# Merged power and sum products, later projection weights and interleaved T·V products in a gated delta-rule layer

## The edit

Three things are done. The powers and the running sums of a level lie side by side in `ES` (zeros, powers, sums), and at levels 1 to 3 one 128-wide matmul per head and chunk multiplies both by the transposed power; at those levels VectorE writes powers and sums in one addition, in which the powers get zeros added; ScalarE copies the transposed powers alone (at level 1 also the powers), and a level starts only when the sums of the level before are there. The T·V products leave `s_first` and are issued one head at a time between the matmuls of level 0 (first chunk) and level 3 (second chunk), so `s_first` comes behind these levels; the transposes of the next tile's normalized input go from behind level 5 to in front of level 4. The projection weights `wp` are no longer loaded in one transfer at the start but in eight, four each at the start of GpSimd's periods 1 and 2.

```diff
-        EE = [sb(f"EE{i}", [128, 2, 4, 64], BF16) for i in range(2)]
-        St = [sb(f"St{i}", [128, 4, 64], BF16) for i in range(2)]
+        ES = [sb(f"ES{i}", [128, 4, 192], BF16) for i in range(2)]
+        E1 = [sb(f"E1_{i}", [128, 4, 64], BF16) for i in range(2)]
...
+            def t_v(s, c, h):
+                cr = slice(c * 64, (c + 1) * 64)
+                e.matmul(out=SB[cr, h * 64:(h + 1) * 64], lhsT=TT[s % 2][cr, (h % 2) * 2 + h // 2, :],
+                         rhs=Vk[s % 2][cr, h * 64:(h + 1) * 64], start=(h == 0), stop=False,
+                         skip_group_check=True)
+
+            def p_level(q, k, s=-1, sc=0):
+                width = slice(64 if k < 4 else 128, 128 if k == 0 else 192)
+                at = slice(width.start - 64, width.stop - 64)
+                for h in range(4):
+                    for c in range(2):
+                        cr = slice(c * 64, (c + 1) * 64)
+                        i = e.matmul(out=PA[cr, h * 128 + at.start:h * 128 + at.stop], lhsT=E1[k % 2][cr, h, :],
+                                     rhs=ES[k % 2][cr, h, width], start=True, stop=True)
+                    if k in (0, 3) and live(s):
+                        t_v(s, sc, h)
+                if k > 0:
+                    i.then_inc(s_levS, 1)
                 if k < 5:
                     for h in range(4):
                         for c in range(2):
                             cr = slice(c * 64, (c + 1) * 64)
-                            if k < 4:
-                                e.matmul(out=PB[cr, h * 64:(h + 1) * 64], lhsT=ee[cr, 1, h, :], rhs=ee[cr, 0, h, :],
-                                         start=True, stop=True)
-                        for c in range(2):
-                            cr = slice(c * 64, (c + 1) * 64)
-                            i = e.matmul(out=PB[cr, 256 + h * 64:256 + (h + 1) * 64], lhsT=ee[cr, 0, h, :],
-                                         rhs=ee[cr, 1, h, :], start=True, stop=True)
+                            i = e.matmul(out=PB[cr, h * 128:h * 128 + 64], lhsT=powers(k)[cr, h, :],
+                                         rhs=E1[k % 2][cr, h, :], start=True, stop=True)
                     i.then_inc(s_levE, 1)
-                if k > 0:
-                    if k == 1:
-                        e.wait_ge(s_S0, q + 1)
-                    else:
-                        e.wait_ge(s_St, 5 * q + k - 1)
-                    for h in range(4):
-                        for c in range(2):
-                            cr = slice(c * 64, (c + 1) * 64)
-                            i = e.matmul(out=PA[cr, h * 64:(h + 1) * 64], lhsT=ee[cr, 1, h, :],
-                                         rhs=St[(k - 1) % 2][cr, h, :], start=True, stop=True)
-                    i.then_inc(s_levS, 1)
...
             def s_first(s, c):
-                for h in range(4):
-                    e.matmul(out=SB[cr, h * 64:(h + 1) * 64], lhsT=TT[s % 2][cr, (h % 2) * 2 + h // 2, :],
-                             rhs=Vk[s % 2][cr, h * 64:(h + 1) * 64], start=(h == 0), stop=False,
-                             skip_group_check=True)
...
+                if live(q):
+                    e.wait_ge(s_EE, 6 * q + 1)
+                    p_level(q, 0, s, 0)
...
+                if live(s):
                     s_first(s, 0)
-                if live(q):
-                    e.wait_ge(s_EE, 6 * q + 1)
-                    p_level(q, 0)
...
+                if live(q):
+                    e.wait_ge(s_EE, 6 * q + 4)
+                    e.wait_ge(s_St, 5 * q + 2)
+                    p_level(q, 3, s, 1)
...
+                if live(s):
                     s_first(s, 1)
-                if live(q):
-                    e.wait_ge(s_EE, 6 * q + 4)
-                    p_level(q, 3)
...
-                if live(q):
-                    e.wait_ge(s_EE, 6 * q + 5)
-                    p_level(q, 4)
-                if live(w):
-                    token_major("wp1", w, og, wp, 1)
-                if live(q):
-                    e.wait_ge(s_EE, 6 * q + 6)
-                    p_level(q, 5)
                 if live(n1):
                     e.wait_ge(s_z, upto(a))
                     e.wait_ge(s_hb["1"], upto(n1))
                     transposes("1", n1)
+                if live(q):
+                    e.wait_ge(s_EE, 6 * q + 5)
+                    e.wait_ge(s_St, 5 * q + 3)
+                    p_level(q, 4)
+                if live(w):
+                    token_major("wp1", w, og, wp, 1)
+                if live(q):
+                    e.wait_ge(s_EE, 6 * q + 6)
+                    e.wait_ge(s_St, 5 * q + 4)
+                    p_level(q, 5)
...
             def s_level(q, k):
                 e.wait_ge(s_levS, 5 * q + k)
-                e.tensor_tensor(out=(TT[q % 2] if k == 5 else St[k % 2])[:, :, :], in0=PA[:, 0:256],
-                                in1=St[(k - 1) % 2][:, :, :], op=Alu.add).then_inc(s_St, 1)
+                if k == 5:
+                    i = e.tensor_tensor(out=TT[q % 2][:, :, :], in0=PP8[:, 0:4, 64:128], in1=sums(k), op=Alu.add)
+                elif k == 4:
+                    i = e.tensor_tensor(out=sums(k + 1), in0=PP8[:, 0:4, 64:128], in1=sums(k), op=Alu.add)
+                else:
+                    i = e.tensor_tensor(
+                        out=ES[(k + 1) % 2][:, :, 64:192].rearrange("q h (t i) -> q h t i", t=2),
+                        in0=PP8[:, 0:4, :].rearrange("q h (t i) -> q h t i", t=2),
+                        in1=ES[k % 2][:, :, :].rearrange("q h (t i) -> q h t i", t=3)[:, :, 0:3:2, :], op=Alu.add)
+                i.then_inc(s_St, 1)
...
             def ee_of(q, k):
                 e.wait_ge(s_levE, 6 * q + k + 1)
...
                 else:
-                    if k == 2:
-                        e.wait_ge(s_S0, upto(q))
-                    e.activation(out=EE[k % 2][:, :, :, :], in_=PB[:, :], func=Act.Copy).then_inc(s_EE, 1)
+                    if k == 1:
+                        i = e.activation(out=powers(1), in_=PP8[:, 0:4, 0:64], func=Act.Copy)
+                    i = e.activation(out=E1[k % 2][:, :, :], in_=PP8[:, 4:8, 0:64], func=Act.Copy)
+                i.then_inc(s_EE, 1)
...
-            for name, dst, done in [("wbgT", wbg, ldkv), ("wkvT", wkv, ldkv), ("wqT", wq, ldq), ("wgT", wg, ldg),
-                                    ("wpT", wp, ldp)]:
+            for name, dst, done in [("wbgT", wbg, ldkv), ("wkvT", wkv, ldkv), ("wqT", wq, ldq), ("wgT", wg, ldg)]:
                 e.dma_start(out=dst[:, :], in_=dr[name][:, :]).then_inc(done, 16)
...
             for p in PERIODS:
                 a, n1, q, s, w = p, p + 1, p - 1, p - 2, p - 3
+                if p in (1, 2):
+                    for cb in range(4 * p - 4, 4 * p):
+                        e.dma_start(out=wp[:, cb * C:(cb + 1) * C], in_=dr["wpT"][:, cb * C:(cb + 1) * C]).then_inc(ldp, 16)
```

More of the change, by code:

```diff
@@ L127, in build_program @@
         PPr = PP[:, :].rearrange("q (r w) -> q r w", r=2)
+        PP8 = PP[:, :].rearrange("q (m w) -> q m w", m=8)
         wf = sb("wf", [128, 8 * C], BF16)
@@ L276, in hh, with powers, sums @@
             return ap.unsqueeze(2).broadcast_to((128, 4, 64))
+        def powers(k):
+            return ES[k % 2][:, :, 64:128]
+        def sums(k):
+            return ES[k % 2][:, :, 128:192]
         def over_heads(ap):
@@ L375, in p_e0 @@
                         cr = slice(c * 64, (c + 1) * 64)
-                        i = e.matmul(out=PB[cr, h * 64:(h + 1) * 64], lhsT=EE[0][cr, 0, h, :], rhs=id2[cr, :],
+                        i = e.matmul(out=PB[cr, h * 64:(h + 1) * 64], lhsT=powers(0)[cr, h, :], rhs=id2[cr, :],
                                      start=True, stop=True)
                 i.then_inc(s_levE, 1)
-            def p_level(q, k):
-                ee = EE[k % 2]
+            def t_v(s, c, h):
[15 more added lines that the diff above has]
+                    i.then_inc(s_levS, 1)
                 if k < 5:
@@ L488, in pe_program @@
                     e.wait_ge(s_qt, upto(s))
-                    s_first(s, 0)
                 if live(q):
                     e.wait_ge(s_EE, 6 * q + 1)
-                    p_level(q, 0)
+                    p_level(q, 0, s, 0)
+                elif live(s):
+                    for h in range(4):
+                        t_v(s, 0, h)
+                if live(s):
+                    s_first(s, 0)
                 if live(a):
@@ L504, in pe_program @@
                     e.wait_ge(s_EE, 6 * q + 2)
+                    e.wait_ge(s_S0, upto(q))
                     p_level(q, 1)
@@ L511, in pe_program @@
                     e.wait_ge(s_EE, 6 * q + 3)
+                    e.wait_ge(s_St, 5 * q + 1)
                     p_level(q, 2)
@@ L514, in pe_program @@
                     if w == 0:
-                        e.wait_ge(ldp, 16)
+                        e.wait_ge(ldp, 128)
                     e.wait_ge(s_og, 2 * (w + 1))
@@ L520, in pe_program @@
                     e.wait_ge(s_S32, 2 * s + 1)
```

(36 more changed lines are left out.)

## What the kernel has to compute

```python
x = x + 0.5 * ffn(layernorm(x))          # ffn: h @ (W + low-rank).T + b
x = x + attn(layernorm(x))
x = x + 0.5 * ffn(layernorm(x))

def attn(x):                             # 16 query heads, 4 key/value heads, D = 64
    q, k, v = conv4(x @ Wq.T), conv4(x @ Wk.T), conv4(x @ Wv.T)
    beta = sigmoid(x @ Wbeta.T + b_beta)
    gk = -exp(A_log) * softplus(x @ Wgk.T + dt_bias)
    g = silu(x @ Wgate.T)
    q, k = l2norm(q), l2norm(k)
    for t in range(T):                   # state S: 64 x 64 per head
        S = S * exp(gk[t])
        S = S + beta[t] * outer(k[t], v[t] - k[t] @ S)
        o[t] = q[t] @ S / 8
    return (rmsnorm(o) * rms_w * g) @ Wproj.T
```

## The kernel as it stood

| what | value |
|---|---|
| median of 3 runs | 2136.66 us (2135.65 to 2137.32) |
| profiled execution's own time | 2133.37 us |
| its span on the slowest core | 2131.6 us |
| TensorE busy (matmul) | 1986.0 us, 93% |
| VectorE busy | 1420.2 us, 67% |
| GpSimd busy | 1325.5 us, 62% |
| ScalarE busy | 1157.1 us, 54% |
| chain that ended last | TensorE 85%, issue 4%, DMA 4%, VectorE 2% |
| TensorE's wait for the first taps and others (L331) | 22.5 us in total, longest 17.1 us |
| TensorE's wait for the first residual half (L643) | 14.0 us, 42 times, longest 0.3 us |
| TensorE busy, 1000 to 1031 us | 30.14 of 31.00 us |
| TensorE busy, 40 to 75 us; DMA share there | 11.61 of 35.00 us; 0.94 |

### Profiler output for the unedited kernel

The page is one execution under the profiler, slowest core; times in us unless marked ns, Lnnn a source line. Parts: engine busy times, 40 slices in busy tenths (PEclk is TensorE's granted clock), DMA queues, the critical chain, the costliest instruction groups (busy, mean ns, idle before and its releaser), DMA issues.

```text
span 2131.6 us, 88723 instructions; the slowest of 8 cores (2121.4 to 2131.6 us)
## 1 busy us (share of the span) xinstructions
PE 1986.0 (93%) x32220; PEld 1434.4 (67%) x32532; DVE 1420.2 (67%) x4042; ACT 1157.1 (54%) x2178; POOL 1325.5 (62%) x1741
## 2 busy tenths in 40 slices
PE   4589999999999999999999999999999999999985
PEld 1566777777677677777767767777776676677752
DVE  5257666766766776676676677667767667666753
ACT  0355555555655555565555555556555555555541
POOL 2256666667666666666766666666676666666553
PEclk9799999999999999999999999999999999999997
DMA  9411211221221221122122122112212212211210
GB/s 208 95 41 54 72 51 59 73 61 50 71 71 48 63 72 57 52 73 67 44 71 71 48 63 72 58 53 72 67 45 70 72 50 61 72 58 52 63 37 30
DMA packets 84264, 136.91 MB, mean 64 GB/s; under 512 B 16490, under 2 KB 65642, under 8 KB 83328
## 3 DMA queue, kind: packets, MB, share of 16 engines
q1 hardware_dynamic: 81888, 123.42, 19.7%
q0 software_dynamic: 1088, 7.67, 2.2%
q10 hardware_dynamic: 864, 0.13, 0.0%
HBM read 53.80 MB, written 33.55 MB: 41 GB/s over the span
## 4 chain that ended last, share of the span: by engine, by line
PE 85%; issue 4%; DMA 4%; SPq 2%; DVE 2%; ACT 1%; POOL 1%; ACTq 0%; DVEq 0%; POOLq 0%
PE D L308 28%; PE D L317 26%; PE D L331 5%; PE TR L338 4%; DMA taps<-raw 3%; PE PP L387 3%; PE PP L402 2%; PE O L439 2%; PE PP L391 2%; PE O L467 2%; SPq L1135 1%; PE SB L431 1%; PE SB L435 1%; DMA brow<-ffn_b 1%; PE SB L447 1%
## 5 line engine op out<-in xcount | busy, mean ns | idle before, releaser
L308 PE MATMUL D<-wf,hT 128*128 128x512 bf16 x1861 | 451.8, 385 | 26.2 <-issue 19.5
L308 PEld LDWEIGHTS D<-wf,hT 128*128 128x128 bf16 x2048 | 186.8, 99 | 201.3 <-issue 15.9
L1019 POOL TENSOR_SCALAR rs<-mv 128x1 f32<-128x1 f32 x192 | 43.4, 226 | 429.2 <-DVE mv L637 429.2
L878 ACT ACTIVATE hb<-xr,rs 128x1024 bf16<-128x1024 f32 x192 | 237.6, 1238 | 105.2 <-POOL rs L1025 104.7
L317 PE MATMUL D<-hT,wq 128*128 128x128 bf16 x4096 | 255.9, 222 | 0.0
L912 ACT ACTIVATE EE<-PP 128x512 bf16<-128x512 f32 x256 | 152.4, 595 | 189.7 <-PE PP L391 170.9
L317 PE MATMUL D<-hT,wg 128*128 128x128 bf16 x4096 | 250.1, 219 | 2.8 <-DVE gate L656 2.8
L317 PEld LDWEIGHTS D<-hT,wg 128*128 128x128 bf16 x4096 | 230.4, 98 | 32.0 <-issue 26.4
L308 PE MATMUL D<-wp,og 128*128 128x512 bf16 x899 | 215.7, 380 | 28.5 <-issue 14.5
L317 PEld LDWEIGHTS D<-hT,wq 128*128 128x128 bf16 x4096 | 237.1, 99 | 2.6
L883 ACT ACTIVATE hT<-TR 128x1024 bf16<-128x1024 bf16 x128 | 131.1, 1024 | 188.1 <-PE TR L338 188.1
(11 more groups left out here) (165 smaller groups left out, 4477.0 us busy)
## 6 DMA issues: line engine op xcount, KB each, us to landing
xr<-x SPq DMA_DIRECT2D x64, 512.0 KB, 4.0
out<-xr SPq DMA_DIRECT2D x64, 512.0 KB, 3.0
taps<-raw SPq DMA_DIRECT2D x384, 65.5 KB, 2.0
taps<-raw SPq DMA_DIRECT2D x384, 65.4 KB, 2.1
xr<-ffn_WT SPq DMA_DIRECT2D x5, 512.0 KB, 11.1
wq<-wqT POOLq DMA_DIRECT2D x1, 2048.0 KB, 28.4
wg<-wgT POOLq DMA_DIRECT2D x1, 2048.0 KB, 39.7
wp<-wpT POOLq DMA_DIRECT2D x1, 2048.0 KB, 52.1
```

What stands on the lines that cost most here:

```text
L308: i = e.matmul(out=D[b][:, :], lhsT=act_T[:, cb, :], rhs=w[:, cb * C + nh * 512: cb * C + (nh + 1) * 512], start=(cb == 0), stop=(cb == 7))
L878: e.activation(out=hb[k][:, :], in_=xr[n % XB][:, :], func=Act.Identity, scale=rs[k][:, 1:2], bias=rs[k][:, 2:3]).then_inc(s_hb[k], 1)
```

## Expected

TensorE's matmul order and number were taken to bound the steady state, transfers the first 75 us. Of 26 us over 64 tiles 13 remain, plus 6 at the start: 19 us, about 2117 us, 8 in 10 between 2095 and 2137.

## On the chip

The kernel now needs 0.85% less time.

The changed kernel takes 2119.5 us (median of the runs) against 2136.2 us before: a ratio of 0.9915, 95% interval 0.9898 to 0.9931. In some runs one die ran at a lower clock; ratios and the medians given for experiments leave those out. The time lies close to the 2117 us forecast; most of the forecast's reasons did not hold.

A forecast was written before the change was run, and what follows sets the result against it.

The forecast's parts named there:

- spreading the T·V products between pairs saves 0.12 us twice: At levels 0 and 3: the four T·V products, 0.24 us standing alone, cost half when spread between pairs on other rows.
- merging saves 0.06 us at each of levels 1 to 3: Power and sum products merged at levels 1 to 3: matmuls fall from 24 to 16, columns unchanged, 0.06 us saved each.
- VectorE's chain after level 3 takes half of the gain: After level 3 VectorE makes U, level 3's sum and the bank-freeing residual; half the gain goes, 13 us remain.
- the later projection weights gain 12 us and 6 us are given back: At the start, moving the weights away gives 12 us; eight transfers in periods 1 and 2 delay taps, costing some 6.
- The sum: Whole kernel: 13 us from the tiles plus 6 us from the start make 19 us, about 2117 us.
- The way to the other side: Each period gains a new 0.6 us wait on VectorE's wider additions: 38 us less 32, about 2143 us; slower 0.11.

## Afterwards

### Why the prediction was right in its number and wrong in most of its reasons

The main cause of the 17 us is the order of TensorE's instructions, in two moves that pay only together: s_first behind levels 0 and 3 in place of ahead of them, and the transposes in front of level 4. The kernel before with nothing changed but these two moves took 2121.3 us (ratio 0.9933, 0.9920 to 0.9946), the full change 2119.5 us (0.9915, 0.9898 to 0.9931). With the first move and the interleaving, but not the second, it took 2135.6 us (0.9999), with the second alone 2136.7 us (1.0008).

- **First move: s_first behind levels 0 and 3.** It makes a tile 0.21 and 0.11 us shorter at the two places. TensorE's products have three shapes, by the part of the array that they use: T·V and the levels are 64×64, the state products of s_first and the convolutions 128×64, the dense products, the transposes and the output products of s_first 128×128. From start to start, the two output products lead to the next product in 0.23 us where it is 128×128 too and in 0.32 us where it is 64×64 or 128×64, and the sixteen products of level 0 take 0.37 us to a 128×128 product and 0.27 us to T·V. So a change of shape costs about 0.1 us. At level 0 the stream went 128×128, 64×64, 128×64, 128×128, 64×64, 128×128; now T·V stands next to the level, and of five changes three are left. At level 3 a convolution of 128×64 follows in place of the last 128×128, and of five changes four are left. Two changes and one, at 0.1 us, are the 0.21 and 0.11 us. The Trainium skill, "TensorEngine Tiling (Array Packing)", section Key Properties, says that changing the tiling mode drains TensorE. The trace agrees in so far as a change costs time, these 0.1 us.
- **Second move: the transposes in front of level 4.** On VectorE three things stand in a row behind s_first: U (what the state update is made from), the sum of level 3 and the residual that frees a PSUM bank, on which the second half of the output projection waits. The kernel before already waited there, about 0.18 us in most tiles. With s_first behind level 3, U comes later, the wait grows to about 0.40 us, and the stretch from the state update of the second chunk to the second half of the query projection grows from 3.36 to 3.68 us, as much as the first move saves. The eight transposes are work that needs none of this, and in front of level 4 they fill the wait: the stretch falls to 3.40 us. Alone they take it from 3.36 to 3.40 us, since they end the wait of 0.18 us and bring two changes of shape, about 0.2 us by estimate. In the changed kernel with the transposes put back TensorE waited 0.52 us a tile, and the kernel took 2143.0 us.

Now the steps of the prediction:

- **That spreading the T·V products between pairs saves 0.12 us twice.** Wrong in its mechanism. In one piece behind the level they made every stretch exactly as long, and the kernel took 2116.8 us. The 0.24 us read for them before were not a cost of standing together: in one piece behind the level the four still took 0.22 us, and by the price above some 0.1 us of either is the change to the shape that follows. The saving came from where s_first stands, which the prediction left out. Its size, 0.24 us a tile, lay by chance near the 0.32 us that the order brings.
- **That merging saves 0.06 us at each of levels 1 to 3.** Right in kind, half in size: 0.03 us at each, 0.09 us a tile. And it is given back: the wider addition takes 0.69 us where the old one took 0.42, it stands in front of the residual, and the stretch behind it is 0.09 us longer than in the kernel with the new order alone (3.49 against 3.40 us). Merging nets about nothing. It was not run alone; this is read from the difference of two runs, which also differ in the interleaving and the weights, each measured as worth nothing.
- **That VectorE's chain after level 3 takes half of the gain.** The right place and the right chain. What the prediction missed is that the diff itself held the remedy: it named the chain and left the move of the transposes out of the sum. Without that move, the loss eats all of the gain and more.
- **That the later projection weights gain 12 us and 6 us are given back.** The 12 us were nearly right (9 us by tile 1), the giving back was not: with the weights among the transfers of the next periods, two tap transfers took 8.45 and 5.60 us, and by tile 5 0.6 us were left, less than the spread of that tile's start among kernels that load alike (211.0 to 215.5 us). With the weights alone put back to the start, the long tap transfers were gone from the chain and the kernel took 2116.3 and 2119.7 us, where a gain of 6 us would have made it 2125.5 us. No gain is left of this term.
- **The sum.** 13 us from the tiles and 6 us from the start were forecast, 16.6 us (from tile 5 to 63) and 0.6 us (up to tile 5) came. Two errors, a gain too small in the tiles and one too large at the start, took each other away; the number was better than its reasons.
- **The way to the other side.** One new wait of 0.6 us a tile on VectorE was named as the way to about 2143 us. The changed kernel with the transposes back is close to it: the wait was 0.52 us, and the time 2143.0 us.

### What to carry to other kernels

When an in-order engine is bound by its own stream, read a change of order as a change of its own: give it a term in the sum, count the changes between shapes of matmul (here 128×128, 128×64 and 64×64), and follow each later result to the engine that consumes it next. A move that saves time can lengthen a wait by as much as it saves; look for independent work to put there before the move is judged useless. And transfers taken off a full start are not free if the first periods after it have transfers on their own critical path.

### What was not expected of the hardware

- Each change between matmuls of 64×64, 128×64 and 128×128 cost TensorE about 0.1 us (0.32 against 0.23 us from the same two products to the next), in a stream whose 64×64 products start some 0.03 us apart in pairs. A 128×64 product counts as a shape of its own.
- Four T·V products on one half of the rows took 0.22 to 0.24 us in one piece, the change to the next shape included, and 0.00 us could be saved by spreading them over the products of a level.
- A third fewer matmuls with the same columns was worth 0.03 us a level (0.78 against 0.75 us at level 1).
